# Graph convolution passes: two scaled 16-bit float terms for three bf16 terms, and the row fetches spread over all passes

### What is the reference?

```python
deg = segment_sum(ones_e, dst) + 1.0;  dinv = rsqrt(deg)
enorm = (dinv[src] * dinv[dst])[:, None];  self_norm = (dinv * dinv)[:, None]
out_cnt = maximum(segment_sum(ones_e, src), 1.0)[:, None]
x_cat = [x]
for i in range(3):
    h = x @ Ws[i]
    agg = segment_sum(h[src] * enorm, dst)
    x_ = relu(agg + self_norm * h + bs[i])
    diff2 = (x_[src] - x_[dst]) ** 2
    gg = tanh(segment_sum(diff2, src) / out_cnt)
    x = (1.0 - gg) * x + gg * x_
    x_cat.append(x)
# then batch normalisation of the concatenation and one product with Wout
```

### What does the change do?

Each feature matrix is multiplied by a power of two found on the chip from its largest magnitude, and split into two f16 terms in place of three bf16 terms. A block of the target pass has 2 x 128 columns and one of the source pass 4 x 128 in one matmul in place of two of 384. The split moves from the linear phase and the target pass to the start of the target pass and of the source pass, and is done over 13 and 12 tiles at a time by ScalarE (high term) and VectorE (low term); the sums are multiplied back. The largest magnitude is kept as a running maximum, turned by TensorE and spread to all partitions. The 45 groups of edge rows of a layer are gathered as 8 in the linear phase, 4 in the target pass and 33 in the source pass. The semaphores are cleared after each layer.

```diff
--- before.py
+++ after.py
@@ -126,8 +126,8 @@
             link(nc.gpsimd.tensor_copy(C.before16[:], C.before[:]))
-FETCH = {"heads": 36, "heads late": NG - 36, "gat": 8, "source": 45, "attention": 36, "attention late": 29}
-HOLD = {"heads": 8, "heads late": 4, "gat": 4, "source": 6, "attention": 4, "attention late": 4}
+FETCH = {"heads": 36, "heads late": NG - 36, "gat": 8, "linear": 8, "target": 4, "source": 33, "attention": 36, "attention late": 29}
+HOLD = {"heads": 8, "heads late": 4, "gat": 4, "linear": 6, "target": 4, "source": 6, "attention": 4, "attention late": 4}
 FIRST = {"heads": 0, "heads late": 36, "gat": 0, "source": 8, "attention": 143, "attention late": 179}
 LAG = 2
@@ -2183,16 +2183,45 @@
 LOADS = 3
-SUMS = 6
-
-
-def split_terms(V, dve, terms, x, rest):
-
-    nc = V.nc
-    V.link(nc.vector.tensor_copy(terms[0], x))
-    V.tt(rest, x, terms[0], ALU.subtract)
-    V.link(nc.vector.tensor_copy(terms[1], rest))
-    return nc.vector.tensor_tensor(terms[2], rest, terms[1], ALU.subtract)
+SUMS = 5
+TERMS = 2
+TOP = 14
+LEAST = 2.0 ** -40
+EXPONENT = 0x7F800000
+
+
+def least_power(V, v):
+
+    V.link(V.v.tensor_single_scalar(v.bitcast(I32), v.bitcast(I32), EXPONENT, ALU.bitwise_and))
+
+
+def scale_of(V, dve, most, sc, p_m, asked, given):
+
+
+
+
+    V.v.tensor_reduce(sc[:, 0:1], most, AX.X, ALU.max).then_inc(asked, 1)
+    dve.wait_ge(given, 1)
+    V.v.tensor_reduce(sc[0:1, 1:2], p_m[0:1, 0:P], AX.X, ALU.max).then_inc(asked, 1)
+    dve.wait_ge(given, 2)
+    V.ts(sc[:, 2:3], p_m[:, P:P + 1], LEAST, ALU.max)
+    least_power(V, sc[:, 2:3])
+    V.link(V.v.reciprocal(sc[:, 3:4], sc[:, 2:3]))
+    V.ts(sc[:, 3:4], sc[:, 3:4], 1.0 + 2.0 ** -10, ALU.mult)
+    least_power(V, sc[:, 3:4])
+    V.ts(sc[:, 3:4], sc[:, 3:4], 2.0 ** TOP, ALU.mult)
+    V.ts(sc[:, 2:3], sc[:, 2:3], 2.0 ** -TOP, ALU.mult)
+
+
+def scale_turns(nc, C, pe, sc, p_m, asked, given):
+
+    pe.wait_ge(asked, 1)
+    nc.tensor.transpose(p_m[0:1, 0:P], sc[:, 0:1], C.ident[:]).then_inc(given, 1)
+    pe.wait_ge(asked, 2)
+    nc.tensor.matmul(p_m[:, P:P + 1], C.ones[0:1, :], sc[0:1, 1:2], start=True, stop=True).then_inc(given, 1)
+
+
+HALVES = (slice(0, 13), slice(13, NT))
...
-def target_pass(nc, C, name, hd, hterms, tau, tterms, dinv, bias, strip, extra, strip_in, next_in, extra_in):
+def target_pass(nc, C, name, a, first_attr, hd, hterms, tau, most, dinv, bias, strip, extra, strip_in, next_in, extra_in):
     with Phase(nc, name) as ph:
         s = ph.sb("s", [P, F])
-        sq = ph.sb("sq", [P, F])
-        rest = ph.sb("rest", [P, F])
+        sc = ph.sb("sc", [P, 4])
+        tmax = ph.sb("tmax", [P, F])
         ps = [ph.ps(f"ps{q}", [P, 512]) for q in range(SUMS)]
         px = [ph.ps(f"px{q}", [P, 4, F]) for q in range(2)]
-        chain, extra_summed, extra_taken, summed, taken = (
-            ph.sem(x) for x in ("chain", "extra_summed", "extra_taken", "summed", "taken"))
+        p_m = ph.ps("p_m", [P, 512])
+        chain, extra_summed, extra_taken, summed, taken, scaled, asked, given, high, low = (
+            ph.sem(x) for x in "chain extra_summed extra_taken summed taken scaled asked given high low".split())
+        scaled_chain = ph.sem("scaled_chain")
+        attr = AttrFetch(nc, C, ph, a, "target", first_attr)
         block = ph.block()
         by_target, by_source = target_strips(C), source_strips(C)
+
+        @block.gpsimd
+        def _(pool):
+            for k in range(FETCH["target"]):
+                attr.step(pool, k)
+            attr.finish(pool)
+
+        @block.scalar
+        def _(act):
+            act.wait_ge(scaled, 1)
+            for half in HALVES:
+                nc.scalar.activation(hterms[:, half, 0, :], hd[:, half, :], ACT.Copy, scale=sc[:, 3:4]).then_inc(high, 1)
...
+            scale_turns(nc, C, pe, sc, p_m, asked, given)
+            pe.wait_ge(low, len(HALVES))
             pe.wait_ge(extra_in[0], 32)
             with pe.Fori(0, NE // EXTRAS) as i:
...
                     for k in range(4):
-                        for q in range(3):
+                        for q in range(TERMS):
                             last = nc.tensor.matmul(px[b][:, k, :], extra[:, bass.ds(i * EXTRAS + b * 4 + k, 1), :].squeeze(1),
                                                     hterms[:, bass.ds(at[b * 4 + k], 1), q, :].squeeze(1),
-                                                    start=(q == 0), stop=(q == 2))
+                                                    start=(q == 0), stop=(q == TERMS - 1))
                     last.then_inc(extra_summed, 1)
             for j in range(NT):
                 pe.wait_ge(strip_in[j % LOADS], 16 * (j // LOADS + 1))
                 if j >= SUMS:
                     pe.wait_ge(taken, j - SUMS + 1)
                 for i in range(NT):
-                    last = nc.tensor.matmul(ps[j % SUMS][:, 0:3 * F], strip[:, j % LOADS, i, :],
+                    last = nc.tensor.matmul(ps[j % SUMS][:, 0:TERMS * F], strip[:, j % LOADS, i, :],
                                             hterms[:, i].rearrange("p q f -> p (q f)"), start=(i == 0), stop=(i == NT - 1))
                 last.then_inc(summed, 1)
         @block.vector
         def _(dve):
+            V = Vector(nc, dve, scaled_chain)
+            V.link(nc.vector.memset(tmax[:], 0.0))
+            scale_of(V, dve, most[:], sc, p_m, asked, given)
+            nc.vector.memset(most[:], 0.0).then_inc(scaled, 1)
+            for k, half in enumerate(HALVES):
+                dve.wait_ge(high, k + 1)
+                nc.vector.scalar_tensor_tensor(hterms[:, half, 1, :], hd[:, half, :], sc[:, 3:4], hterms[:, half, 0, :],
+                                               ALU.mult, ALU.subtract).then_inc(low, 1)
+            dve.wait_ge(low, len(HALVES))
             V = Vector(nc, dve, chain)
             nc.vector.memset(s[:], 0.0).then_inc(extra_taken, 2)
             with dve.Fori(0, NE // EXTRAS) as i:
@@ -2274,7 +2329,7 @@
                     dve.wait_ge(extra_summed, i * 2 + b + 1)
                     for k in range(4):
                         here = hd[:, bass.ds(at[b * 4 + k], 1), :].squeeze(1)
-                        put = nc.vector.tensor_tensor(here, here, px[b][:, k, :], ALU.add)
+                        put = nc.vector.scalar_tensor_tensor(here, px[b][:, k, :], sc[:, 2:3], here, ALU.mult, ALU.add)
                         if k < 3:
                             put.then_inc(chain, 1)
                             dve.wait_ge(chain, i * 6 + b * 3 + k + 1)
@@ -2284,25 +2339,29 @@
             for j in range(NT):
                 dve.wait_ge(summed, j + 1)
                 t = tau[:, j, :]
-                nc.vector.tensor_reduce(t, ps[j % SUMS][:, 0:3 * F].rearrange("p (q f) -> p f q", q=3), AX.X,
-                                        ALU.add).then_inc(taken, 1)
+                V.stt(t, ps[j % SUMS][:, 0:F], sc[:, 2:3], hd[:, j, :], ALU.mult, ALU.add)
+                nc.vector.scalar_tensor_tensor(t, ps[j % SUMS][:, F:2 * F], sc[:, 2:3], t, ALU.mult, ALU.add).then_inc(taken, 1)
                 dve.wait_ge(taken, j + 1)
-                V.tt(t, t, hd[:, j, :], ALU.add)
                 V.stt(t, t, dinv[:, j:j + 1], bias, ALU.mult, ALU.add)
                 V.ts(t, t, 0.0, ALU.max)
-                split_terms(V, dve, [tterms[:, j, q] for q in range(3)], t, rest[:])
-                V.tt(sq[:], t, t, ALU.mult)
-                V.link(split_terms(V, dve, [tterms[:, j, q] for q in range(3, 6)], sq[:], rest[:]))
-
-
-def source_pass(nc, C, name, a, first_attr, gg, tau, tterms, ocnt, old, new, strip, extra, strip_in, extra_in, real):
-
-
-
-    GROUPS = 3
+                V.tt(tmax[:], tmax[:], t, ALU.max)
+            V.link(nc.vector.tensor_copy(most[:, 0:F], tmax[:]))
+
+
+def source_pass(nc, C, name, a, first_attr, gg, tau, most, ocnt, old, new, strip, extra, strip_in, extra_in, real):
+
+
+
+    GROUPS = 5
     with Phase(nc, name) as ph:
         s = ph.sb("s", [P, 2, F])
-        ps = [ph.ps(f"ps{q}", [P, 2, 512]) for q in range(GROUPS)]
+        sc = ph.sb("sc", [P, 6])
+        sq = ph.sb("sq", [P, NT, F])
+        tterms = ph.sb("tterms", [P, NT, 2, TERMS, F], F16)
+        ps = [ph.ps(f"ps{q}", [P, 512]) for q in range(GROUPS)]
+        p_m = ph.ps("p_m", [P, 512])
+        split_chain, scaled, turns_asked, turns_given, high, low = (
+            ph.sem(x) for x in "split_chain scaled turns_asked turns_given high low".split())
         px = [ph.ps(f"px{q}", [P, 2, 2, F]) for q in range(2)]
         chain, extra_summed, extra_taken, summed, taken, asked, given = (
             ph.sem(x) for x in ("chain", "extra_summed", "extra_taken", "summed", "taken", "asked", "given"))
@@ -2310,9 +2369,6 @@
         block = ph.block()
         by_source = source_strips(C)
-        def terms(j, h):
-            return tterms[:, j, 3 * h:3 * h + 3].rearrange("p q f -> p (q f)")
-
...
+            scale_turns(nc, C, pe, sc, p_m, turns_asked, turns_given)
+            pe.wait_ge(low, 2 * len(HALVES))
```

(81 more changed lines are left out.)

### What does the profiler show before the change?

The page is one execution under the profiler, slowest core; times in us unless marked ns, Lnnn a source line. Parts: engine busy times, 40 slices in busy tenths (PEclk is TensorE's granted clock), DMA queues, the critical chain, the costliest instruction groups (busy, mean ns, idle before and its releaser), DMA issues. The chain is left out here.

```text
span 5324.8 us, 81866 instructions
## 1 busy us (share of the span) xinstructions
PE 3449.7 (65%) x21828; PEld 2578.7 (48%) x21829; DVE 3451.3 (65%) x10986; ACT 1261.2 (24%) x3804; POOL 3205.4 (60%) x4033
## 2 busy tenths in 40 slices
PE   4552237768882466637896897989678788724443
PEld 1221136646672355524564554555667777623333
DVE  7884567759995677776544734743778788754443
ACT  2662036651110111100000000000156666510000
POOL 4887778887783577720572274077067677227774
PEclk7786668885555555557897898889899999965555
DMA  9000037668763444426684775767046566311112
GB/s 367 3 3 3 19 95 200 197 185 242 224 205 74 99 102 100 102 34 120 146 195 91 158 184 136 156 143 178 1 140 167 148 174 169 84 27 52 53 53 45
DMA packets 925278, 648.82 MB, mean 122 GB/s; under 512 B 588786, under 2 KB 820860, under 8 KB 921212
## 3 DMA queue, kind: packets, MB, share of 16 engines
q1 hardware_dynamic: 808460, 394.26, 29.2%
q0 software_dynamic: 116464, 250.40, 18.1%
HBM read 439.15 MB, written 205.20 MB: 121 GB/s over the span
## 5 line engine op out<-in xcount | busy, mean ns | idle before, releaser
L524 POOL DMA_INDIRECT records<-graph_r,graph_addr x391 | 501.9, 1284 | 193.4 <-issue 174.2
L1157 POOL DMA_INDIRECT fild_g<-table,fild_ring x416 | 395.4, 950 | 265.6 <-ACT fild_ring L1171 139.1
L1157 POOL DMA_INDIRECT gatBp_g<-table_head,gatBp_ring x416 | 415.6, 999 | 228.3 <-issue 125.6
L1221 PE MATMUL fild_ps<-fild_g,fild_oh 128*128 128x128 f32 x832 | 213.2, 438 | 350.2 <-DMA fild_g<-table,fild_ring 227.2
L1110 PE MATMUL pairs_p_b<-pairs_blk,pairs_oh 128*128 128x256 f16 x1024 | 278.6, 299 | 139.9 <-ACT pairs_blk L1132 121.2
L1221 PEld LDWEIGHTS fild_ps<-fild_g,fild_oh 128*128 128x128 f32 x832 | 185.2, 328 | 378.0 <-DVE fild_oh L1272 225.3
L163 POOL DMA_INDIRECT gcn0e_held_source<-in_edge_attr,recD x180 | 176.7, 982 | 317.1 <-POOLq L86 262.6
L1132 ACT CAST pairs_blk<-pairs_p_b 128x512 f16<-128x512 f32 x512 | 284.4, 587 | 342.5 <-PE pairs_p_b L1112 239.7
L163 POOL DMA_INDIRECT gatAp_held_heads_late<-table_heads,gatA_head_index x272 | 290.7, 1069 | 96.6 <-issue 82.2
L1087 DVE TENSOR_TENSOR pairs_oh<-iota,graph_keys 128x1536 bf16<-128x1536 bf16 x256 | 241.0, 957 | 134.4 <-PE pairs_p_b L1112 125.8
L163 POOL DMA_INDIRECT gcn1e_held_source<-in_edge_attr,recD x180 | 176.4, 980 | 243.3 <-POOLq L86 188.8
(11 more groups left out here) (764 smaller groups left out, 10045.6 us busy)
## 6 DMA issues: line engine op xcount, KB each, us to landing
gcnw_strip<-pairs SPq DMA_DIRECT2D x150, 800.0 KB, 6.2
pairs<-gatA_skip SPq DMA_DIRECT2D x27, 1600.0 KB, 38.6
pairs<-pairs_blk SPq DMA_DIRECT2D x640, 64.0 KB
gatAp_g<-head_rows SPq DMA_DIRECT2D x104, 272.0 KB, 2.9
gatAp_rowb<-loc SPq DMA_DIRECT2D x104, 256.0 KB
gatBp_rowb<-loc SPq DMA_DIRECT2D x104, 256.0 KB, 3.3
attD_g<-attrD SPq DMA_DIRECT2D x104, 256.0 KB, 4.3
attS_g<-attrS SPq DMA_DIRECT2D x104, 256.0 KB, 4.2
```

The source lines that it names most:

```text
L524: self.nc.gpsimd.indirect_dma_start(self.records, bass.IndirectOffsetOnAxis(ap=self.addr[:, c:c + 1], axis=0), self.r[:, c, :], None, boun ...
L1157: pool.indirect_dma_start(rows(u, k), None, table, bass.IndirectOffsetOnAxis(ap=ring[:, u, k:k + 1], axis=0)).then_inc(gathered[u], 16)
L1221: last = nc.tensor.matmul(at(k), oh[:, k, :], rows[:, k, :], start=True, stop=True)
```

### How fast was the old version?

| | |
|---|---|
| median of three runs | 5338.85 us |
| profiled execution | 5326.5 us |
| its span in the trace | 5324.8 us |
| TensorE busy | 3449.7 us (65%) |
| VectorE busy | 3451.3 us (65%) |
| GpSimd busy | 3205.4 us (60%) |
| ScalarE busy | 1261.2 us (24%) |
| mean granted TensorE clock | 0.732 |
| one graph convolution layer, from one linear phase's first ScalarE copy (2840.42 us) to the next one's (3287.33 us) | 446.9 us |

### What did the forecast say?

TensorE was taken to set both passes, with DMA limiting strips after the change. Per layer 60 + 3 + 6 + 2 less 15, 11 and 2, about 43 us; three layers 130 us, giving 5208 us, 8 in 10 between 5150 and 5255.

### Faster or slower?

Faster: a run takes 3.1% less time than it did.

The kernel after takes 5171.88 us (median of four runs, 5168.31 to 5177.08) against 5338.19 us for the kernel before in the same comparison. The ratio is 0.9686, with a 95% interval of 0.9674 to 0.9699: 166 us less. The prediction was 5208 us, in a range of 5150 to 5255.

A forecast was written before the change was run, and what follows sets the result against it.

The forecast's parts named there:

- TensorE sets the source pass and its time goes by columns: Source pass: 625 matmuls of 512 columns at the same time per column, 218 ns each, 136 us, 68 us less.
- check GpSimd for 33 groups: Source pass: GpSimd's 33 groups of row fetches need 186 us against some 205 us of the pass.
- the source strips at 145 us: Source pass loop: 145 us in place of 205, 60 us less, with strips and row fetches sharing the DMA limit.
- the reading of 193 GB/s as a limit: Strip loads: DMA share 1.00 at 193 GB/s taken as a real limit, 4.2 us for a strip of 0.8 MB.
- the target pass near 104 us: Target pass: about 70 us by columns, but strip loading keeps it near 104 us against 107, 3 us less.
- the shorter tail: End of the target pass: a gain of 2 us per layer.
- Scaling and splitting: New pass starts, per layer: 15 us given back in the source pass and about 11 us in the target pass.
- Extra blocks: Extra blocks of the target and source passes: perhaps 6 us shorter in both together.
- the linear phase as it was: Linear phase: five split steps become three, 8 groups of fetches are added at 45 us; stays near 52 us.
- Clearing the semaphores: Semaphore clearing after each layer: costs 2 us.
- The danger named: Both strip loops: TensorE's clock halves in DMA waits, loops take 140 and 270 us, about 5690 us total; slower 0.04.
- the two DMA terms: Strip loops held by DMA at 193 GB/s: source loop 145 us, target pass near 104 us.

### Why was the prediction right, and which of its terms were not?

The forecast was 5208 us, with a range of 5150 to 5255; 5171.9 us were measured. Its 130 us of gain became 166. The two parts of the change, shorter matmuls and spread row fetches, were tried apart and together, which gives the cause:

| | all 45 fetches in the source pass | fetches spread over three phases |
|---|---|---|
| three bf16 terms | 5337 us (before) | 5335 us |
| two f16 terms | 5318 us | 5172 us (after) |

The main cause of the 166 us: the two f16 terms cut the columns of the source pass's matmuls from 480,000 to 320,000 a layer, and its strips from 204.7 to 136.2 us of TensorE; this became time because GpSimd, which had filled the source pass to its end as well, was given 33 groups of edge rows there in place of 45. With the terms alone the kernel is 19 us faster, with the spread alone 2 us, inside the measurement's uncertainty. The two together give about eight times the sum of the parts.

- The forecast said TensorE sets the source pass and its time goes by columns. That is right for the strips: 0.43 ns a column before and after, at a granted clock of 0.99, the 2.4 GHz level. With the same columns in twice as many matmuls the kernel took 5170.12 us and the loop 137.7 us, so halving the number of matmuls and weight loads gave 1.5 us of the 68.5 at most. The Trainium skill, in "TensorE: Matmul & The Clock Gate", section "Back-to-back issue gap", gives N / 2.4 + 2.5 ns for the isolated gap between matmuls of N columns, 216 ns for 512; by that rule, the trace's 218 ns agrees. The same section's sustained figure of about 131 ns for 512 columns is not what this stream of loads and matmuls ran at.
- It named TensorE as the only bound of the source pass. That was incomplete. GpSimd's last store of the pass was issued 1.7 us after VectorE's last instruction before the change. With the terms changed and all 45 groups left in the pass GpSimd ran 264 us, and all else stood idle for its last 76.6 us. The forecast did check GpSimd for 33 groups (186 us by its sum, 198 us in the trace from 2974.3 to 3171.9 us), found it would fit, and so came out right; it did not say that without the move the gain would be gone. That it did fit was in part luck. The 12 us too few in its sum are nearly all in the start of the pass, where 12 fetches took 25.5 us in place of 15 while VectorE ran its long passes, and GpSimd's last store came 0.8 us after VectorE's end. GpSimd still ends the source pass after the change: the next layer begins 11.0 us after VectorE's last instruction, against 1.3 us where GpSimd was done early. As an estimate from these two, a better division of the fetches could win up to 9.7 us a layer, less what they cost elsewhere; no run tried one.
- It put the source strips at 145 us, expecting the DMA engines to hold TensorE up, as strips at 193 GB/s and the row fetches together need more than a strip's matmuls last. The loop took 136.2 us with no wait at all, while 226 GB/s moved. This term was 9 us a layer too cautious. Its step that failed is the reading of 193 GB/s as a limit: in the target pass before the change TensorE took a new strip every 4.1 us and got it, with one wait of 3 to 4 us a pass, so 193 GB/s was nearly what it asked for, and not shown to be all that it could get.
- It kept the target pass near 104 us because its strips bound it. The kind of limit was right, shown by loading only half of each later strip: the stretch from its first strip to the source pass fell from 102.2 to 78.8 us and the whole by 65 us. The size was off. Once TensorE ran ahead, a strip of 0.82 MB came every 3.74 us at the median, by the spacing of VectorE's first instruction on each, 219 GB/s, not every 4.2. So this stretch lost 13.2 us, 4 of them in the tail behind the last matmul, where the sum had 5 with the shorter tail. The forecast also took TensorE as what set this pass before; VectorE's work there took 4.12 us a strip, as long as TensorE's, and had to get shorter too. The Trainium skill, in "DMA: Bandwidth & Descriptors", section "Why small descriptors are slow (HBM only)", counts 11 cycles for the 8 beats of a 256-byte descriptor; a strip's rows are 256 bytes, and that alone, as an estimate from the page's 435 GB/s, would leave 316 GB/s. The measured 219 GB/s is lower and decides; no run here shows what else takes the rest.
- Scaling and splitting were put at 11 and 15 us. They took 10.0 and 15.6 us. Extra blocks were put at 6 us less and gave 7.6 us.
- It left the linear phase as it was, at about 52 us. After the change it is 52.5 us, but 45.3 before at the same milestones: the stretch of 52 us that was read began 9.5 us ahead of the phase, in the wait at the end of the source pass before it. The 7.2 us are GpSimd's: with the shorter terms and no fetches there the phase took 34.4 us, and with three bf16 terms and the fetches 52.4. So 11 us that VectorE's shorter work would have given were hidden behind the fetches.
- Clearing the semaphores was priced at 2 us a layer. With it and the spread fetches put into the kernel before, GpSimd was done early and the next layer began 1.3 us after VectorE's last instruction, so it is 1.3 us at most.
- The danger named, that TensorE's clock falls in loops that wait for DMA, did not come: 0.95 in the target loop with 23 us of waits, 0.99 in the source loop. In the stretches where TensorE waits for VectorE the clock was 0.50, the 1.2 GHz level, before and after.

The sum per layer was 43 us; 55 us were measured. The difference is the two DMA terms (9 and 8 us) less the 7 us of the linear phase, and 2 to 3 us of small terms.

### What carries over to other kernels?

Before shortening the busiest engine of a stage, look when every other engine of that stage ends, not how busy it is: GpSimd was busy for 78% of the source strips (160.5 of 204.7 us), yet its chain was as long as TensorE's. Work that is independent of the stage has to be moved out together with the cut, into phases where its engine idles, and up to the length of those phases only: beyond it, as in the linear phase, where 8 groups made 52.5 us of 34.4, it costs. Look at the stage's other engines for a second chain as long as the first, too: VectorE's in the target pass was. A DMA share of 1.00 at a rate that the consumer itself sets is no proof of a limit; the rate is known only when the consumer waits.

### What did the runs show of the hardware beyond what was expected?

- The profile's DMA share is no ceiling at 1: it read 1.17 at 202 GB/s in the target loop that waited for strips, 1.00 at 193 GB/s in the one that hardly did, and 0.99 at 226 GB/s where rows of 512 bytes were fetched beside the strips.
- GpSimd's indirect fetch of 128 rows took 0.95 us at the median and 0.30 us to the next one, 5.6 us a group with its store, and kept that pace whether or not TensorE's loop ran. It did not keep it beside VectorE's arithmetic passes over 3200 elements, where single fetches took 3.2 to 4.2 us, in the kernel before as after; beside a fill of the same size they took 0.94 to 1.00 us. In the kernel after:

```profile
2978.12 3.43 DVE L2435 SCALAR_TENSOR_TENSOR gcn1e_sq<-gcnw_tau,gcn1e_sc 128x3200 f32<-128x3200 f32 x1
2978.12 4.23 POOL L163 DMA_INDIRECT gcn1e_held_source<-in_edge_attr,recD  x1 [0.30 <-issue]
```

- A phase that GpSimd ends costs more than its last instruction: from its last store to the next phase's first instruction 7.0 us passed in the kernel before, 9.7 us after and 7.5 us with the terms changed and all fetches in the source pass, against 1.3 us from VectorE's end where GpSimd was done long before. The wait for the stores to land is in it.
